# One-core cross-attention and mixture-of-experts kernel: all four row groups of scores issued together, attention chain in shared PSUM banks, rounds by tile

**Trace summary.** One profiled execution on the slowest core, in us unless ns is written; L12 is line 12 of the kernel. 1 busy time (PEld: TensorE's weight loads), 2 busy tenths in 40 slices (PEclk: granted clock), 3 DMA queues, 4 the chain that ended last, 5 costly groups with the idle time before them and its releaser, 6 DMA issues.

```text
span 158.9 us, 3073 instructions
## 1 busy us (share of the span) xinstructions
PE 142.6 (90%) x1047; PEld 116.7 (73%) x1047; DVE 83.6 (53%) x218; ACT 73.5 (46%) x154; POOL 72.1 (45%) x125
## 2 busy tenths in 40 slices
PE   6998999999999999999999653799999999999940
PEld 2544877667666686947999562699999999998640
DVE  0679976767776776558771100513333343731624
ACT  3117566555446547377053301525555555554500
POOL 4498932012056773021067775345445454556400
PEclk9999999999999999999999969569999999999997
DMA  4843893994000112957311219912866401820052
GB/s 119 265 149 132 240 249 134 243 290 153 4 4 0 38 34 79 284 198 242 119 34 35 71 44 261 310 52 67 261 213 180 135 33 22 275 70 21 0 165 83
DMA packets 15246, 21.08 MB, mean 133 GB/s; under 512 B 1890, under 2 KB 11238, under 8 KB 15232
## 3 DMA queue, kind: packets, MB, share of 16 engines
q1 hardware_dynamic: 13184, 18.28, 38.3%
q0 software_dynamic: 1472, 2.14, 4.1%
q10 hardware_dynamic: 576, 0.47, 0.9%
HBM read 16.20 MB, written 5.60 MB: 137 GB/s over the span
## 4 chain that ended last, share of the span: by engine, by line
PE 63%; DVE 8%; POOL 7%; another core or an unknown queue 6%; issue 5%; ACT 4%; DMA 4%; POOLq 0%; ACTq 0%; DVEq 0%
PE ps L1218 17%; PE ps L1205 17%; PE ps L1052 8%; PE ps L951 4%; POOL slots_dram L527 3%; PE ps L1026 3%; PE ps L1037 3%; DMA g_area<-y_dram 2%; PE ps L1162 2%; PE ps L1190 2%; DVE s_max L737 2%; ACT n_area L629 2%; POOL rstd L410 1%; DMA y_dram<-x_area,g_area 1%
## 5 line engine op out<-in xcount | busy, mean ns | idle before, releaser
L888 DVE TENSOR_TENSOR hid<-n_area 128x512 f32<-128x512 f32 x38 | 26.3, 691 | 47.7 <-issue 30.0
L542 POOL DMA_INDIRECT y_dram<-x_area,g_area x30 | 30.0, 1001 | 25.8 <-ACT x_area L645 18.8
L629 ACT ACTIVATE n_area<-ps 128x512 f32<-128x512 f32 x38 | 22.7, 596 | 30.1 <-PE ps L1205 19.6
L1218 PE MATMUL ps<-w,hid 128*128 128x128 f32 x128 | 19.6, 303 | 3.3 <-issue 2.3
L527 POOL DMA_INDIRECT slots_dram<-rows,slot x16 | 16.3, 1019 | 13.5 <-DVE rows L809 8.1
L1218 PEld LDWEIGHTS ps<-w,hid 128*128 128x128 f32 x128 | 18.0, 217 | 4.3 <-issue 4.3
L1052 PE MATMUL ps<-v_area,p_area 128*128 128x72 f32 x160 | 19.9, 271 | 0.0
L1205 PE MATMUL ps<-v_area,p_area 128*128 128x128 f32 x112 | 16.8, 291 | 2.8 <-issue 2.8
L1052 PEld LDWEIGHTS ps<-v_area,p_area 128*128 128x128 f32 x160 | 19.1, 192 | 0.1
L1205 PE MATMUL ps<-v_area,w 128*128 128x128 f32 x128 | 17.2, 277 | 0.8 <-issue 0.8
L645 ACT ACTIVATE x_area<-ps,g_area 128x128 f32<-128x128 f32 x30 | 11.0, 367 | 13.3 <-PE ps L1218 9.4
(11 more groups left out here) (149 smaller groups left out, 181.9 us busy)
## 6 DMA issues: line engine op xcount, KB each, us to landing
p_area<-w_all SPq DMA_DIRECT2D x14, 512.0 KB, 4.6
w<-w_all SPq DMA_DIRECT2D x9, 512.0 KB, 3.9
g_area<-slots_dram SPq DMA_DIRECT2D x7, 264.0 KB, 3.3
slots_dram<-empty SPq DMA_DIRECT2D x1, 1122.0 KB, 8.6
slots_dram<-empty SPq DMA_DIRECT2D x1, 858.0 KB, 7.3
x_area<-x SPq DMA_DIRECT2D x2, 256.0 KB, 3.3
y_dram<-x_area,g_area POOLq DMA_INDIRECT x30
g_area<-y_dram SPq DMA_DIRECT2D x2, 192.0 KB, 2.5
```

Source lines behind the costliest of these rows:

```text
L542: pool.indirect_dma_start(out=y_dram, out_offset=bass.IndirectOffsetOnAxis(ap=xg[:, i, ID:ID + 1].bitcast(U32), axis=0), in_=y_sb[:, i % Y ...
L629: act.activation(r[:, u % RSLOTS, :], ps[:, UP_BANK[u % UPBANKS], :], ACT.Relu).then_inc(relu_done, 1)
L888: dve.tensor_tensor(hid[:, u % HSLOTS, :], r[:, u % RSLOTS, :], r[:, u % RSLOTS, :], ALU.mult)\
L1218: last = pe.matmul(ps[:, Y_BANK[i % 2], 0:D], lhsT=hid[:, u % HSLOTS, f * P:(f + 1) * P], rhs=wt[:, FF + f * P:FF + (f + 1) * P], start=(f ...
```

**Timings so far.**

| What | Value |
|---|---|
| time before, median of 3 | 160.03 us (159.83 to 160.16) |
| the profiled execution's own time | 160.84 us |
| its span, granted TensorE clock | 158.9 us, 0.963 |
| TensorE (PE) busy | 142.6 us, 90% of the span |
| VectorE / ScalarE / GpSimd busy | 83.6 / 73.5 / 72.1 us |
| score products (L1026), 64 instructions | 12.6 us busy, mean 470 ns |
| maximum (L737) and subtraction (L745), 16 each | 796 and 799 ns |
| chain that ended last | TensorE 63%, VectorE 8%, GpSimd 7%, another core or an unknown queue 6% |

**Computes.**

```python
h = layernorm(x)                                   # per token, 128 wide
q, k, v = per-head 8x8 products of h, ctx, ctx     # 16 heads of 8
energy = einsum('nqhd,nkhd->nhqk', q, k)           # masked with -1e20
x = x + softmax(energy / sqrt(128)) @ v @ Wo.T + bo
f = layernorm(x).reshape(1024, 128)
p, i = top_k(softmax(f @ router_w.T), 2)           # 8 experts
p = p / p.sum(-1)
out = mlp(f, shared) + sum over the two chosen experts of p * mlp(f, expert)
x = x + out                                        # mlp = square(relu(f @ fc.T)) @ proj.T, 512 wide
```

**Patch.** Rounds go by tile: the four mask products of a tile are followed by the four row groups (two per half) one right behind the other; the second half's mask products wait for the subtraction of the previous tile's second half. The transposed output and its projection use a free part of the V products' bank, the transposed normalised row and the logits the bank of the other small products, so each follows its own waits. The normalised transposition and the logits come one tile later than the projection. The dummy products in the rounds, and a wait for the subtraction beside one of them, go; four stay in the first round, and three dummies stand in the tail. The first ranking is done at tile 6 instead of at round 10 (tile 5). In the tail the shared expert's down products go block by block, and the routed products come behind the last logits. ScalarE, VectorE and GpSimd have their instructions put in the matching order: in a tile ScalarE does the copy of the normalised row (q-3), of the output (q-2), the copy of the transposed probabilities and the exponential of the first half, the second copy, the row copy (q-3), the norm (q-2) and the second exponential; GpSimd does one more inverse root ahead of the first ranking and its others between the row scatters of set 0. These parts and the constants are left out below.

```diff
--- before.py
+++ after.py
@@ -72,7 +68,8 @@
 XSLOTS = 20
 UPBANKS = 3
 
-ROUTED = QLAG + 2 * SETS[0][1]
+ROUTED = SETS[0][1] + 2
+RANKED = ROUTED + 1
 
 
 def xattn_moe(nc, x, ctx_t, mask, small, wo_r, bo, w_all, out):
...
@@ -299,9 +296,14 @@
             n = SETS[b][1] - SETS[b][0] + 1
             return ps[:, MISC_BANK, 64:64 + n * NE].rearrange("p (t e) -> p t e", e=NE)
 
-        def chain_bank(q):
-
-            return 3 if q == NT - 2 else MISC_BANK
+        def out_ps(q):
+
+
+            return ps[:, 3, 0:P] if q == NT - 2 else ps[:, PV_BANK, 256:256 + P]
+
+        def norm_ps(q):
+
+            return ps[:, 3, 0:P] if q == NT - 2 else ps[:, MISC_BANK, 0:P]
 
         def shared_ps(b, t):
 
...
@@ -856,31 +873,36 @@
                 with nc.allow_low_precision("whole numbers below eight"):
                     dve.tensor_reduce(tile_net[:, b, 0:n], tile_cmp[:, 0:n, :], AX_X, ALU.add).then_inc(net_done, 1)
 
-            for k in range(NU):
-                q = (k - QLAG) // 2
-                if k == ROUTED:
-                    top_of(q - 1)
-                    route(0)
-                if k >= QLAG and k % 2 == 0:
-                    attention_out(q)
-                if k > QLAG and k % 2 == 0 and k != ROUTED:
-                    top_of(q - 1)
-                scores_max(k)
-                if k == ROUTED:
+            for q in range(NT):
+                scores_max(2 * q)
+                if q == RANKED:
                     read_ranks(0)
                     count_extra(0)
-                scores_sub(k)
-                if k >= QLAG and k % 2 == 0:
-                    residual(q)
-                if k == 0:
+                scores_sub(2 * q)
+                if q >= 2:
+                    residual(q - 2)
+                if 2 <= q < NT - 1:
+                    residual_stats(q - 2)
+                scores_max(2 * q + 1)
+                scores_sub(2 * q + 1)
+                if q == NT - 1:
+                    residual_stats(q - 2)
+                if q == 0:
                     dve.wait_ge(x_in[1], 16)
                     layer_norm_stats(0, x_sb, 1)
-                if k == 2:
+                if q == 1:
                     layer_norm_apply(1, 0, x_sb, xn, 1)
-                if k == ROUTED + 1:
+                if q >= 3:
+                    top_of(q - 3)
+                if q == ROUTED:
+                    route(0)
+                if q >= 1:
+                    attention_out(q - 1)
+                if q == RANKED:
                     weigh(0)
-                if k == ROUTED + 3:
+                if q == RANKED + 1:
                     nets(0)
+
             def square(u):
                 dve.wait_ge(relu_done, u + 1)
                 if u >= HSLOTS:
...
@@ -1002,30 +1025,32 @@
             keep_warm(1)
             pe.wait_ge(ident_ready, 2)
 
-            def scores(k):
-                b, qt, half = k // UPB, k % UPB // 2, k % 2
-                if k < UPB:
+            def scores(q):
+
+                b, qt = q // TB, q % TB
+                if b == 0:
                     pe.wait_ge(xn_read, qt + 1)
-                    pe.wait_ge(bias_ready, 1 if k < 2 else 2)
-                if k == 0:
+                    pe.wait_ge(bias_ready, 1 if q == 0 else 2)
+                if q == 0:
                     pe.wait_ge(kblk_ready, 1)
-                if k == 1:
                     pe.wait_ge(v_read, 1)
-                if k == UPB:
+                if q == TB:
                     pe.wait_ge(kblk_ready, 2)
                     pe.wait_ge(bias_ready, 3)
                     pe.wait_ge(xn_read, TB + 1)
-                at_least(pe, sub_done, k - 1)
-                for i in range(2):
-                    pe.matmul(heads_of(2 * (k % 2) + i), lhsT=ident_bf[:, :],
-                              rhs=mask_bias[:, b * TB + qt, :].unsqueeze(1).broadcast_to([P, JH, SK]),
-                              start=True, stop=False)
-                q = slice(qt * P, (qt + 1) * P)
-                for i in range(2):
-                    dims = slice((2 * half + i) * RG, (2 * half + i + 1) * RG)
-                    last = pe.matmul(heads_of(2 * (k % 2) + i), lhsT=xn_t[dims, b, q], rhs=kblk[dims, b, :, :],
-                                     start=False, stop=True)
-                last.then_inc(score_done, 1)
+                for half in range(2):
+                    at_least(pe, sub_done, 2 * q - 1 + half)
+                    for i in range(2):
+                        pe.matmul(heads_of(2 * half + i), lhsT=ident_bf[:, :],
+                                  rhs=mask_bias[:, q, :].unsqueeze(1).broadcast_to([P, JH, SK]),
+                                  start=True, stop=False)
+                at = slice(qt * P, (qt + 1) * P)
+                for g in range(2 * H // UH):
+                    dims = slice(g * RG, (g + 1) * RG)
+                    ins = pe.matmul(heads_of(g), lhsT=xn_t[dims, b, at], rhs=kblk[dims, b, :, :],
+                                    start=False, stop=True)
+                    if g % 2 == 1:
+                        ins.then_inc(score_done, 1)
 
             def transpose_probs(k):
                 pe.wait_ge(exp_done, k + 1)
...
@@ -1043,6 +1068,7 @@
                 b, q, half = k // UPB, k // 2, k % 2
                 pe.wait_ge(pt_read, k + 1)
                 at_least(pe, attn_done, q)
+                at_least(pe, x2_done, min(q, NT - 2))
                 if k == 0:
                     pe.wait_ge(vblk_ready, 2)
                 if k == UPB:
...
@@ -1055,33 +1081,30 @@
 
             def transpose_attn(q):
                 pe.wait_ge(attn_done, q + 1)
-                if q == 0:
-                    pe.wait_ge(xn_read, TB + 1)
                 if q == NT - 2:
                     pe.wait_ge(sub_done, NU)
-                else:
-                    at_least(pe, top_read, min(q, NT - 2))
-                if q == SETS[0][1]:
-                    pe.wait_ge(rank_read, 1)
-                pe.transpose(ps[:, chain_bank(q), 0:P], attn[:, :], ident[:, :]).then_inc(at_done, 1)
+                pe.transpose(out_ps(q), attn[:, :], ident[:, :]).then_inc(at_done, 1)
 
             def project_out(q):
                 pe.wait_ge(at_read, q + 1)
                 if q == 0:
                     pe.wait_ge(wo_in, 16)
-                pe.matmul(ps[:, chain_bank(q), 0:D], lhsT=attn_t[:, :], rhs=wo_sb[:, 0:D],
+                pe.matmul(out_ps(q), lhsT=attn_t[:, :], rhs=wo_sb[:, 0:D],
                           start=True, stop=True).then_inc(proj_done, 1)
 
             def transpose_xn2(q):
-                if q < NT - 2:
-                    pe.wait_ge(x2_done, q + 1)
-                    keep_warm(DUMMIES.get(q, 1), MISC_BANK)
+                if q == 0:
+                    pe.wait_ge(xn_read, TB + 1)
+                elif q != NT - 2:
+                    pe.wait_ge(top_read, min(q, NT - 2))
+                if q == SETS[0][1]:
+                    pe.wait_ge(rank_read, 1)
                 pe.wait_ge(xn2_done, q + 1)
-                pe.transpose(ps[:, chain_bank(q), 0:P], rows[:, q, 0, 0:D], ident[:, :]).then_inc(xt2_done, 1)
+                pe.transpose(norm_ps(q), rows[:, q, 0, 0:D], ident[:, :]).then_inc(xt2_done, 1)
 
             def logits(q):
                 pe.wait_ge(xn2_read, q + 1)
-                pe.matmul(ps[:, chain_bank(q), 0:NE], lhsT=xn2_t[:, q // TB, q % TB * P:(q % TB + 1) * P],
+                pe.matmul(norm_ps(q)[:, 0:NE], lhsT=xn2_t[:, q // TB, q % TB * P:(q % TB + 1) * P],
                           rhs=wo_sb[:, D:D + NE], start=True, stop=True).then_inc(logit_done, 1)
 
             def ranks(b):
...
@@ -1103,39 +1126,37 @@
                 total = pe.matmul(rank[:, last - first, :], lhsT=ones[:, :], rhs=sel_sum[:, b, :], start=True, stop=True)
                 total.then_inc(rank_done, 1)
 
-            for k in range(NU):
-                q = (k - QLAG) // 2
-                scores(k)
-                if k == 1:
+            for q in range(NT):
+                scores(q)
+                if q == 0:
                     transpose_x(2)
                     transpose_x(3)
-                if VT_AT <= k < VT_AT + 3:
-                    transpose_v(k - VT_AT)
-                if k == ROUTED:
+                    transpose_v(0)
+                    pe.wait_ge(xn_read, TB)
+                    keep_warm(4, PROB_BANK)
+                if q == 1:
+                    transpose_v(1)
+                if q == 2:
+                    transpose_x1()
+                if q == RANKED:
                     ranks(0)
-                elif k >= QLAG and k % 2 == 0:
-                    transpose_attn(q)
-                if k == 1:
-                    pe.wait_ge(xn_read, TB)
-                    keep_warm(2, PROB_BANK)
-                if k >= 1:
-                    transpose_probs(k - 1)
-                if k > QLAG and k % 2 == 1:
-                    transpose_xn2(q)
-                if k == ROUTED:
-                    pe.wait_ge(sub_done, k)
```

(220 more changed lines are left out.)

**Effect.** The kernel now needs 0.6% more time.

The changed kernel takes 160.96 us (median of 42 runs, 159.55 to 162.63) against 159.85 us before (42 runs, 158.75 to 160.92): a ratio of 1.006, 95% interval 1.0042 to 1.0078. It is slower by 0.6%. The ratio leaves out four runs of the changed kernel that lie over 1.5% above its fastest. The profiled execution took 161.51 us with a span of 159.5 us (before 160.84 and 158.9) and a granted TensorE clock of 0.959 (0.963).

What follows compares the result with a forecast made beforehand. TensorE was taken to set the pace in the attention rounds and stay busy nearly to the end: six rounds save some 5 us, the tail gives back 1, so 160.03 - 4 = 156.0 us, range 152.6 to 159.9.

Steps and rivals of the forecast that it cites:

- The attention rounds: Rounds where TensorE sets the pace: ordinary 6.79 to 6.2 us, ranking 8.62 to about 7; six save some 5 us.
- its TensorE is busy nearly to the end, so most of that reaches the end: Routed stage: it starts about 4 us earlier, and most of that comes off the total, 160.03 - 4 = 156.0 us.
- does not touch it, but moves it: TensorE's unexplained stall in pieces between 88 and 101 us, 6.30 us in one; the change shifts it, making the range wide.
- The strongest counter-case: Stall between 88 and 101 grows over 5 us meeting other transfers, first set's rows some 3 us later: 161.5 us; slower 0.15.
- First set's rows: Within the strongest case for a slower kernel: the first set's rows are sent some 3 us later.

**Why the prediction was wrong.**

The prediction was 156.0 us (152.6 to 159.9); the kernel took 160.96 us and was 0.6% slower than before.

**The attention rounds: right.** It was forecast that four overlapping row groups and the removed dummy products and waits would bring a round from 6.79 us to about 6.2 and the ranking round from 8.62 to about 7, and the last logits from 73.75 to near 69. The trace after has 6.00, 7.07 and 69.22 us. Eight score instructions take 0.80 us where four took 0.79. The Trainium skill's page "TensorEngine Tiling (Array Packing)", section Key Properties, says that different tiles can run weight loads and products in parallel; the 0.80 us agrees with that. By the prediction's own figures the six rounds save 4.6 us (five times 0.59, and 1.62), which it rounded up to some 5. TensorE does wait 0.39 us a round between the two halves' transposes, as forecast (0.4).

**The step that failed: "its TensorE is busy nearly to the end, so most of that reaches the end".** TensorE's lead in the routed stage was taken to be a lead at the end. But between the fourth routed tile (tile 3, counted from 0) and tile 13, the first of the second token set, TensorE does not set the pace. It crawls there, in both kernels, while and after GpSimd scatters the rows of the second set (ten indirect DMAs, about 1.3 us apart, with result scatters right behind them). Tile 3 started 3.0 us sooner than before (about 4 were forecast), and from tile 3 to tile 13 it then took 34.6 us instead of 31.0. With the row scatters of the second set left out, the same stretch took 20.3 us and the kernel 146.75 us.

**The main cause: the second set's scatter did not start sooner.** It started at 80.27 us after the change and at 80.20 before, though the logits that it hangs on came 4.53 us sooner. The change moved the first routed up products behind the shared expert's down products, and left VectorE to square the first routed tile ahead of reading the second ranking. The ranks, multiplied by 71.75 us, were read at 76.30. The gain was spent in that wait. Reading the ranks first, with TensorE's order as it is in the changed kernel, started the scatter at 76.42 us, and the kernel took 157.28 us, 0.9792 of the time before (0.9716 to 0.9868): 3.6 us less than the 160.9 us of the kernel before beside it, where 4 were forecast.

**Where the lead went.** The logits were 4.53 us ahead and tile 3 was 3.0 us ahead. Tile 4 was 1.65 us ahead, for the most part because TensorE waited 1.10 us for VectorE's square of tile 1, which stands behind the same ranking. The down product of tile 7 was 1.59 us ahead (103.00 against 104.59 us). From there to tile 13 it took 9.55 us after and 7.40 before: the crawl ended 2.2 us later, and the granted clock of the products behind it was 0.62 from 105 to 110 us, not 0.90. So tile 13 started 0.56 us behind, and the span ends 47.0 and 46.9 us behind tile 13.

**The crawl was seen and mispriced.** The prediction named it as a stall, held that the change "does not touch it, but moves it", and left it to the range. Its end did not come sooner with TensorE's lead (103.0 us against 100.8), as the scatter's start did not. Delaying the scatter by 3.8 us in the kernel before let tiles 5 to 8 run at full pace, put the crawl on later ones, and cost 1.9 us (ratio 1.0122, 1.0064 to 1.0181). So the crawl goes with the scatter and not with a place in TensorE's work, but not one for one: tile 13 starts 31.8 us after the scatter's start before, 32.3 after, 32.5 with the ranks read first, and 29.5 with the scatter held back. The strongest counter-case, 161.5 us with a stall that grows by over 5 us when it meets other transfers, came near the measured time, and tile 3 to tile 13 did grow, by 3.6 us. That it met other transfers is not shown, and the scatter that stayed behind is, so its nearness is in part luck.

**First set's rows: no harm seen.** They are loaded from 67.81 us on instead of 61.61, as was feared, but the shared down products now fill TensorE until 72.58 us, when it transposes them.

**Open.** Why the scatter holds TensorE up is not shown. ScalarE waits up to 6.7 us in the changed kernel for releases that the profile cannot name, and TensorE stands idle for up to 1.1 us between single instructions with no wait of their own. A load of 16 KB of instructions is not enough for it: without the second set's row scatters one ran between 86 and 88 us, and TensorE stayed busy. The ten row scatters are also not alone. Scatters of finished results that had queued up behind them follow without a pause: four before, five after, three with the ranks read first, eight with the scatter held back. The last of ScalarE's unnamed waits ends about 2 us behind this unbroken run in all four kernels (at 100.3, 101.6, 95.3 and 110.3 us, against 98.3, 99.6, 93.4 and 107.9 us). So the crawl may last as long as that run does, and a scatter that starts late against TensorE's work would then have a longer run and a longer crawl. This fits the 1.9 us for a delay of 3.8, but no run took the result scatters alone out of it, and leaving out the rows broke the run up as well.

**What to carry to other kernels.**

When a stage gets faster, follow its last result to the transfer that hangs on it, on every engine's order: a lead on the busiest engine can be worth nothing if another engine reads that result behind something that was moved back. When the busiest engine slows down in a stretch with no wait of its own, ask first which transfer runs there, and see whether the stretch moves with the transfer or with the work. Products moved behind others also move everything that waits for them in order.

**What the runs showed of the hardware that was not expected.**

- Back-to-back indirect scatters from GpSimd (ten of rows, then five of results, 1.3 us apart), with the half clock behind them, cost TensorE 14.3 us over ten routed tiles (34.6 us against 20.3 with the row scatters left out and the result scatters at least 0.79 us apart), although they move little: 50 GB/s from 85 to 90 us in the changed kernel. Plain loads at 370 GB/s in the kernel without the row scatters left TensorE at full pace.
- The crawl starts late: TensorE first stands idle 7.8 to 11.8 us after the first scatter, in the four kernels with the scatter. It lasts past the last row scatter: where the scatter was held back that one was issued at 96.63 us, and TensorE was busy 1.31 of 5 us between 105 and 110 us, with result scatters issued up to 106.91 us. The granted clock falls to half (1.2 GHz) in and behind the crawl: 0.50 in that window.
